# Moving each value product of an attention step behind one more projection unit, with the roundings of the attention outputs moved along

**Profiler page.** The page is one execution under the profiler, slowest core; times in us unless marked ns, Lnnn a source line. Parts: engine busy times, 40 slices in busy tenths (PEclk is TensorE's granted clock), DMA queues, the critical chain, the costliest instruction groups (busy, mean ns, idle before and its releaser), DMA issues.

```text
span 1729.2 us, 26675 instructions
## 1 busy us (share of the span) xinstructions
PE 1622.4 (94%) x7864; PEld 1364.1 (79%) x7864; DVE 1103.0 (64%) x1992; ACT 650.3 (38%) x1815; POOL 804.5 (47%) x1234
## 2 busy tenths in 40 slices
PE   9989999999999999889999999989799999999999
PEld 8877888777787888777787877778678787888887
DVE  5675666667666777766675666657744766856233
ACT  3544445454444545444444454444431110111110
POOL 4644455454445545444455545444304655755010
PEclk9999999999999999999999999999999999999999
DMA  5544434344454444444443444442311121210102
GB/s 189 160 136 131 162 120 138 127 138 139 135 161 122 139 131 139 134 133 139 149 140 118 135 139 138 137 147 92 109 37 40 52 64 33 85 58 21 37 0 97
DMA packets 182162, 194.67 MB, mean 113 GB/s; under 512 B 20192, under 2 KB 147168, under 8 KB 178016
## 3 DMA queue, kind: packets, MB, share of 16 engines
q1 hardware_dynamic: 172896, 178.33, 31.6%
q10 hardware_dynamic: 9216, 15.73, 3.7%
HBM read 121.11 MB, written 57.15 MB: 103 GB/s over the span
## 4 chain that ended last, share of the span: by engine, by line
PE 30%; POOL 26%; issue 23%; DVE 10%; DMA 7%; SPq 3%; ACT 1%; POOLq 0%; ACTq 0%; DVEq 0%
PE ps_r L1144 12%; PE ps_o L1144 10%; POOL nf_line L459 9%; POOL probs L475 7%; PE ps_s L1144 6%; DMA w_ffn_dram<-nf_line 6%; POOL qkv_lo L430 4%; POOL nf_line L468 2%; SPq L289 2%; DVE nf_line L844 2%; DVE nf_line L845 2%; POOL nf_line L452 2%; DVE nf_line L851 2%; POOL nf_line L453 2%; PE ps_s L1261 1%
## 5 line engine op out<-in xcount | busy, mean ns | idle before, releaser
L1144 PE MATMUL ps_r<-xnT_hi,qkv_hi 128*128 128x512 f32 x768 | 317.9, 414 | 0.3 <-DVE xnT_lo L808 0.3
L1144 PE MATMUL ps_r<-xnT_lo,qkv_hi 128*128 128x512 f32 x768 | 312.7, 407 | 0.0
L1144 PE MATMUL ps_r<-xnT_hi,qkv_lo 128*128 128x512 f32 x768 | 310.9, 405 | 0.0
L649 ACT ACTIVATE probs<-probs,negmax 128x128 f32<-128x128 f32 x512 | 198.8, 390 | 154.2 <-DVE negmax L898 153.9
L452 POOL TENSOR_SCALAR nf_line<-nf_q 128x256 f32<-128x256 int32 x84 | 36.8, 438 | 394.0 <-DMA w_ffn_dram<-nf_line 203.1
L475 POOL TENSOR_TENSOR probs<-probs,rsum 128x512 f32<-128x512 f32 x128 | 133.3, 1043 | 185.3 <-DVE rsum L906 184.2
L1144 PE MATMUL ps_r<-wo_hi,oT_hi 128*128 128x512 f32 x512 | 205.0, 400 | 0.0
L1144 PE MATMUL ps_r<-wo_lo,oT_hi 128*128 128x512 f32 x512 | 199.5, 390 | 0.0
L1144 PE MATMUL ps_r<-wo_hi,oT_lo 128*128 128x512 f32 x512 | 199.4, 390 | 0.0
L459 POOL TENSOR_SCALAR nf_line<-nf_line 128x256 f32<-128x256 f32 x420 | 183.4, 437 | 26.3
L1144 PEld LDWEIGHTS ps_r<-xnT_hi,qkv_lo 128*128 128x128 f32 x768 | 152.6, 199 | 34.1
(11 more groups left out here) (94 smaller groups left out, 3582.3 us busy)
## 6 DMA issues: line engine op xcount, KB each, us to landing
turn_dram<-turned SPq DMA_DIRECT2D x160, 256.0 KB, 2.0
pT_lo<-turn_dram SPq DMA_DIRECT2D x512, 64.0 KB, 2.0
w_raw<-w_qkv_dram SPq DMA_DIRECT2D x15, 1536.0 KB, 6.7
w_raw<-w_o_dram SPq DMA_DIRECT2D x16, 1024.0 KB, 5.1
vshift<-vtile ACTq DMA_DIRECT2D x48, 256.0 KB, 3.5
nf_q<-codes_dram SPq DMA_DIRECT2D x84, 128.0 KB, 2.3
nf_am<-absmax_dram SPq DMA_DIRECT2D x168, 64.0 KB, 2.7
w_ffn_dram<-nf_line SPq DMA_DIRECT2D x84, 128.0 KB, 2.2
```

The source lines that it names most:

```text
L649: last = act.activation(probs[:, j, t, :], probs[:, j, t, :], ACT.Exp, bias=negmax[:, j % 2, t:t + 1], accum_out=rowsum[:, j, t:t + 1])
L1144: last = pe.matmul(ps, s, m, start=(a == 0), stop=(a == n - 1))
```

**Old kernel.**

- time, median of three runs: 1725.87 us
- time of the profiled execution: 1731.1 us
- its span: 1729.2 us
- granted TensorE clock, mean: 0.967
- PE busy: 1622.4 us (94%)
- DVE busy: 1103.0 us (64%)
- POOL busy: 804.5 us (47%)
- ACT busy: 650.3 us (38%)

**Computes.**

```python
D_MODEL, N_Q, N_KV, HD, SLIDE = 512, 32, 8, 128, 64

def attn(x, wq, wk, wv, wo):
    q = (x @ wq.T).reshape(B, N, N_Q, HD).transpose(0, 2, 1, 3)
    k = (x @ wk.T).reshape(B, N, N_KV, HD).transpose(0, 2, 1, 3)
    v = (x @ wv.T).reshape(B, N, N_KV, HD).transpose(0, 2, 1, 3)
    s = einsum('bhgnd,bhmd->bhgnm', q_grouped, k) / sqrt(HD)
    s = where((j <= i) & (i - j < SLIDE), s, -inf)
    o = einsum('bhgnm,bhmd->bhgnd', softmax(s), v)
    return o @ wo.T

def ffn(x, gate_q, gate_absmax, up_q, up_absmax, down_q, down_absmax):
    Wg, Wu, Wd = dequant_nf4(...), dequant_nf4(...), dequant_nf4(...)
    return einsum('bsm,hm->bsh', silu(x @ Wg.T) * (x @ Wu.T), Wd)

x = x + attn(layernorm(x), wq, wk, wv, wo)
x = x + ffn(layernorm(x), ...)
```

**Modification.** In each attention step TensorE makes `values(j)` one unit later: `values(0)` after query 2, `values(1)` after query 3, `values(2)` after output 0, `values(3)` after output 1. ScalarE's and VectorE's roundings of the outputs (`oT(j)`) move behind the copies and additions that now come first. No product, copy or transfer is added or dropped.

```diff
--- before.py
+++ after.py
@@ -681,20 +681,20 @@
                 point("query0")
                 if ahead:
                     q_copy(i, c + 1, 1)
+                point("query1")
+                if ahead:
+                    q_copy(i, c + 1, 2)
                 oT(0)
-                point("query1")
+                point("query2")
                 pT(2)
                 if ahead:
-                    q_copy(i, c + 1, 2)
+                    q_copy(i, c + 1, 3)
                 oT(1)
-                point("query2")
+                point("query3")
                 pT(3)
-                if ahead:
-                    q_copy(i, c + 1, 3)
                 oT(2)
-                point("query3")
+                point("out0")
                 oT(3)
-                point("out0")
                 if ahead:
                     vtile_hi(i, c + 1)
                     shift_v(i, c + 1)
@@ -957,22 +957,22 @@
                 pT(0)
                 pT(1)
                 point("query0")
-                oT(0)
                 point("query1")
                 chunk(1, nf_least)
+                oT(0)
+                point("query2")
                 pT(2)
                 oT(1)
-                point("query2")
                 chunk(1, nf_halves, nf_scaled)
+                point("query3")
                 pT(3)
+                residual(i, c, 0)
                 oT(2)
-                point("query3")
-                residual(i, c, 0)
+                point("out0")
+                residual(i, c, 1)
                 oT(3)
-                point("out0")
                 if ahead:
                     values_lo(i, c + 1)
-                residual(i, c, 1)
 
             def residual(i, c, k):
 
@@ -1295,20 +1295,20 @@
                 point("query0")
                 if ahead:
                     query(i, c + 1, 1)
-                values(0)
                 point("query1")
                 if ahead:
                     query(i, c + 1, 2)
-                values(1)
+                values(0)
                 point("query2")
                 if ahead:
                     query(i, c + 1, 3)
-                values(2)
+                values(1)
                 point("query3")
                 outputs(i, c, 0)
-                values(3)
+                values(2)
                 point("out0")
                 outputs(i, c, 1)
+                values(3)
 
             def four(f, t):
```

**After the run.** Run time stayed within half a per cent, down by 0.4%.

The changed kernel takes 1721.54 us (median of 17 runs, 1712.59 to 1725.92) where the kernel before takes 1727.98 us (median of 17 runs): ratio 0.996, 95% interval 0.9946 to 0.9973. That is faster, as forecast, and inside the range, but only 6.4 us where 17 us had been forecast (1726 to 1709 us).

A forecast was written before the change was run, and what follows sets the result against it. It took a chain of waits through the sync queue, a 4-bit weight store and GpSimd as the bound, with only 1.28 us of TensorE. 11 to 19 us from pairs plus 3 us at the ends: 1726 - 18 = 1708, predicted 1709 us, range 1680 to 1726.

The forecast's parts named there:

- filling the wait at the first value product would not give its full length: At values(0): one more unit ahead, about 2.7 us, seems to fill the 2.6 us wait, but most of that gain was disbelieved.
- The tempting sum: At values(0) and the slow matmuls behind it: some 4 us a step, over 100 us in all; rejected by the prediction.
- TensorE would get ahead and wait again, partly at query 2: TensorE gets ahead by one unit, then waits again, partly at query 2 for the value copy, partly at values(0).
- each pair of ordinary steps gains 0.7 to 1.2 us, in the even step: Before VectorE's third and fourth softmax block in even steps: its waits for TensorE go, 11 to 19 us over 16 pairs.
- the ends give about 3 us: Steps at the ends, which have no dequantisation: a little more gain, 3 us.
- the sum took all 16 pairs of steps as alike: Over all attention steps: 0.7 to 1.2 us for each of 16 pairs, 11 to 19 us in all.
- The fear that the late rounding of the last output would slow the softmax behind it: Last output's rounding, behind values(3): delays next softmax 0.5 us in each of 32 steps, 1742 us; slower by over 0.2%: 0.11.

**Why the prediction was right in its direction and wrong in its sum.**

Outright: outside two of the 32 steps the change gained about what was forecast, 15.5 us with those two steps left in the old order, and it lost more than half of that in the two, where TensorE waited up to 6.27 us for a transposition that now stood ahead of the value products. The kernel went from 1727.98 to 1721.54 us (ratio 0.996). With those transpositions moved one unit later it took 0.9875 of the time before, with the two steps put back to the old order 0.991, and with the new order in those two steps alone 1.0068, which is 11.6 us slower.

**That filling the wait at the first value product would not give its full length: right, but the reason given was half of it.** The tempting sum was 4 us a step, over 100 us. It was rejected because the chain of waits held only 1.28 us of TensorE per pair of steps, and otherwise ran from the first value product over the sync queue, a store of dequantised weights and GpSimd's dequantisation to the next step's normalisation. For the odd steps that is so: VectorE waited 1.78 us for GpSimd's normalisation there. With that store issued ahead of the big weight load instead of behind it, and TensorE's order as before, the normalisation came 20.4 us behind the value product of the step before instead of 23.2 us, and the kernel took 1667.27 us for 1727.86 us.

For the even steps the reading missed TensorE. The chain had a piece of 12.84 us there without a releaser. VectorE took the first normalised block without a wait, 0.65 us after it was ready, and what it had waited for were TensorE's scores, 15.5 us of TensorE's work behind the first value product of the odd step. The change shortened that work to 11.2 us, but GpSimd's loop stood close behind: afterwards VectorE waited 2.11 us for the normalisation in the even step. So the loop capped the gain, as forecast, while it had not set these steps before.

The Trainium skill, in "DMA: Bandwidth & Descriptors", section "Queues, rings and completion order", says that each DMA engine takes a queue's descriptors in ring order. The trace agrees: issued 0.64 us behind a 1.5 MB weight load, the store's landing took 6.20 us, and the first stores of all even steps took 6.3 us in the median, those behind the 1 MB load of the odd steps 5.0 us. Issued ahead of the load they took 1.7 to 1.8 us.

**That TensorE would get ahead and wait again, partly at query 2: right.** Its wait at the first value product fell from 80.3 to 33.1 us, and a new one of 27.6 us for the turned values stood at query 2. In an even step of the steady part the old wait was as long as ever, 2.42 us for 2.36 us, and the 512-column matmuls behind it still took 0.63 us: the granted clock of those moments was the lower of its two levels, 1.2 GHz. In odd steps the wait at the value product shrank to 0.27 us and the matmuls behind it took 0.40 us. That lifted the mean granted clock from 0.967 to 0.980, and it was worth little here, because afterwards GpSimd set both kinds of step.

**That each pair of ordinary steps gains 0.7 to 1.2 us, in the even step: right.** A steady even step went from 37.91 to 37.00 us, an odd one from 38.04 to 38.12 us. In the even step the stretch from the first normalisation to the first value product fell from 17.12 to 15.86 us, as VectorE's waits for TensorE in it went away. Over steps 2 to 13 and 16 to 30 the gain was 5.7 + 9.6 = 15.3 us, 13.8 us of it in 12 even steps; forecast were 11 to 19 us for all 16 pairs.

**That the ends give about 3 us: right.** The spans differ by 8.3 us. The ordinary steps gave 15.3 us, and steps 14 to 16 lost 7.0 + 6.5 - 3.6 = 9.9 us, so 2.9 us are left for the rest.

**The step that failed: the sum took all 16 pairs of steps as alike.** Steps 14 and 15 (numbered from 0) carry the transpositions of the second batch's tokens, four in each. The third waits for a tile that VectorE normalises only behind its split of the probabilities. In the old order TensorE reached it behind the first value product and waited 0.68 us. In the new one it stands, with query 2, ahead of that product; TensorE waited 6.27 us and 5.09 us, and the product came a whole projection (twelve matmuls) after the wait instead of at once. The two steps took 43.8 and 44.2 us where they had taken 36.8 and 37.7 us. With the third and fourth transposition moved behind the first value products the whole change was worth 21.0 us (1710.07 for 1731.09 us), a little more than the 17 us forecast. The hint was in the diff: it moved the value products against named points of the step, and the work that some steps hang on those points went uncounted.

**The fear that the late rounding of the last output would slow the softmax behind it: not borne out.** It would have cost 0.5 us in every step. The steady odd step changed by 0.1 us, the even one got faster. VectorE did wait longer for ScalarE's exponentials ahead of its reciprocals (69.3 us in all for 29.7 us), but the scores came so much sooner that the first reciprocal of the even step still came 18.0 us behind the value product of the step before, where it had come after 19.9 us, and GpSimd began to normalise only 2.9 us after it.

**What the early store gave beyond its loop.** It took 60.6 us off where 30 to 45 us had been expected. The 12 ordinary even steps gave 24.8 us and the 13 odd ones 36.3 us, and for the even ones at most 0.7 us each had been counted. The missing term is TensorE's clock. In the kernel before, and in the one with the new order in steps 14 and 15 alone, the even steps 6 to 12 and 22 to 30 fall into three groups by the time that TensorE needed in the odd step ahead from the first value product to the second:

| first to second value product, odd step | even steps | length of the even step |
|---|---|---|
| 3.5 us | 2 | 36.5 to 36.9 us |
| 5.0 to 5.1 us | 11 | 37.8 to 37.9 us |
| 6.0 to 6.3 us | 5 | 38.6 to 39.1 us |

The matmuls and their order are the same in all three; what differs is how many of them ran at the lower clock behind the wait. With the early store that wait is 0.3 to 0.4 us in steady odd steps and the time 3.5 to 3.6 us in all of them. So about 1.1 us of the 1.6 us that a steady even step gained can be put down to the clock (an estimate, 37.9 less 36.8 us), the rest to GpSimd's earlier normalisation.

**What to carry to other kernels.**

An engine with a wait in every step and 94% busy need not set every step. Follow the chain of waits from one occurrence of the waited-for product to the next, look at each kind of step by itself, and where the chain has a long piece without a releaser, ask the consumer what it waited for last. Here one kind of step went by GpSimd and the sync queue and the other by TensorE, with the first 0.65 us behind it, so that reordering TensorE gained about 1 us in two steps and then only moved its wait. Once the loop was cut, the same reordering was worth 33.6 us instead of 15.5 us. And when a product is moved past a named point of a step, look up everything that some of the steps hang on that point, since two special steps of 32 took back more than half of the gain here.

**What the runs showed of the hardware.**

A small transfer (128 KB) issued 0.64 us behind a 1.5 MB load on the same queue landed after 6.20 us, and a loop over four engines waited for it. Swapping the two issues, with no byte less moved, took 60.6 us off in the old order of TensorE's work and 78.7 us in the new one.

TensorE's clock did not always fall behind a wait of the same length. In the 25 ordinary steps of the kernel before (3 to 13 and 17 to 30) TensorE waited 2.0 to 4.5 us at the first value product. Behind 22 of these waits some of the next twelve matmuls of 512 columns took 0.63 us, behind the other three (2.36, 2.36 and 3.12 us) none took over 0.40 us. With the early store the odd steps waited 0.3 to 0.8 us, and in none of those 13 did a matmul slow.

VectorE's operations on two operands in SBUF took 0.41 to 0.42 us alone, and 1.38 to 1.51 us while GpSimd split the output weights (1036.59 to 1041.98 us of the kernel before). VectorE's timeline in an odd step and in an even one:

```profile
1012.95 0.41 DVE L844 TENSOR_TENSOR nf_line<-nf_line 128x256 f32<-128x256 f32 x1
1013.28 0.42 DVE L845 TENSOR_TENSOR nf_line<-nf_line 128x256 f32<-128x256 f32 x1
...
1037.99 1.43 DVE L844 TENSOR_TENSOR nf_line<-nf_line 128x256 f32<-128x256 f32 x1
1039.34 1.51 DVE L845 TENSOR_TENSOR nf_line<-nf_line 128x256 f32<-128x256 f32 x1
```

The Trainium skill, in "SBUF — State Buffer", section "SBUF: two separate sides", says that a VectorE instruction with two inputs in SBUF and a GpSimd instruction that reads SBUF exclude each other on a shared port for a whole instruction. The trace agrees with it: GpSimd's four subtractions took 5.39 us, 1.35 us each, and VectorE's stretched instructions have about that length. The stretched instructions lie on the chain in even steps, ahead of the split of the probabilities. Moving them was not tried, so what they cost the kernel is not shown.
